# Moving the second batch's high halves and value copies from ScalarE to VectorE

**Profile.** How to read it: one execution, slowest core, us unless ns; L and a number is a source line. 1 busy time by engine, 2 the same in 40 slices (tenths; PEclk the granted TensorE clock), 3 DMA queues, 4 the chain that set the end, 5 groups by cost and what they waited for, 6 DMA issues and landing times.

```text
span 114.3 us, 3214 instructions; the slowest of 8 cores (113.8 to 114.3 us)
## 1 busy us (share of the span) xinstructions
PE 106.7 (93%) x1114; PEld 61.1 (53%) x1114; DVE 82.4 (72%) x329; ACT 88.7 (78%) x152; POOL 26.6 (23%) x47
## 2 busy tenths in 40 slices
PE   5989999999999999999999999999999999999930
PEld 2346565453243533543446464665586897688920
DVE  2666898603028449989656998989899889999940
ACT  4226999989999899899998999699644975585720
POOL 7556600000000003290013402000533056303100
PEclk9999999999999999999999999999999999999997
DMA  2895630146720000000000000000000000000140
GB/s 63 183 141 169 213 90 8 64 165 110 195 67 9 0 0 0 6 0 0 6 0 0 9 0 0 6 0 0 0 6 0 0 3 9 0 0 0 49 137 18
DMA packets 4852, 4.93 MB, mean 43 GB/s; under 512 B 480, under 2 KB 4576, under 8 KB 4832
## 3 DMA queue, kind: packets, MB, share of 16 engines
q1 hardware_dynamic: 4832, 4.68, 15.9%
HBM read 2.84 MB, written 1.84 MB: 41 GB/s over the span
## 4 chain that ended last, share of the span: by engine, by line
PE 82%; ACT 6%; DVE 3%; issue 3%; DMA 2%; POOL 1%; ACTq 0%; DVEq 0%
PE banks L815 26%; PE banks L797 15%; PE banks L902 4%; PE banks L917 4%; PE banks L828 4%; PE banks L710 4%; PE banks L866 4%; ACT e_buf L1061 4%; PE banks L844 3%; PE banks L859 3%; PE banks L721 2%; DMA x_all<-x 2%; PE banks L909 2%; PE banks L886 2%; PE banks L728 1%
## 5 line engine op out<-in xcount | busy, mean ns | idle before, releaser
L1061 ACT ACTIVATE e_buf<-banks 128x1024 f32<-128x1024 f32 x64 | 61.5, 1044 | 4.0 <-PE banks L797 3.7
L815 PE MATMUL banks<-e_buf,v_aug 128*32 128x256 f32 x512 | 35.1, 386 | 0.0
L606 POOL TENSOR_TENSOR rstd<-mean_var,minus_half 128x2 f32<-128x2 f32 (+2 forms) x18 | 12.7, 704 | 43.2 <-DVE mean_var L1093 43.1
L797 PE MATMUL banks<-rows 32*128 32x256 f16 x256 | 21.8, 273 | 0.3
L815 PEld LDWEIGHTS banks<-e_buf,v_aug 128*32 128x32 f32 x512 | 12.8, 109 | 12.3 <-issue 6.8
L797 PEld LDWEIGHTS banks<-rows 32*128 32x128 f16 x256 | 6.7, 92 | 19.1 <-ACT e_buf L1061 13.8
L613 DVE TENSOR_SCALAR xn<-x_all,mean_var,rstd 128x128 f32<-128x128 f32 x32 | 10.7, 372 | 1.2 <-POOL rstd L606 1.1
L1235 DVE COPY u_sb<-banks 128x512 f32<-128x512 f32 x8 | 5.5, 691 | 5.2 <-PE banks L815 5.1
L630 POOL TENSOR_TENSOR v_aug<-vd,v_aug 128x256 f32<-128x256 f32 x2 | 1.7, 882 | 30.4 <-DVE v_aug L1126 30.4
L1086 DVE BATCH_NORM_STATS2 stats<-x_all 128x6 f32<-128x128 f32 x32 | 7.8, 282 | 1.1 <-DMA x_all<-x 0.9
L710 PE MATMUL banks<-ident,xn 128*128 128x128 f32 x32 | 6.7, 294 | 0.3 <-DVE xn L613 0.2
(11 more groups left out here) (153 smaller groups left out, 177.6 us busy)
## 6 DMA issues: line engine op xcount, KB each, us to landing
rows<-halves_dram SPq DMA_DIRECT2D x10, 128.0 KB, 3.9
halves_dram<-hi SPq DMA_DIRECT2D x2, 256.0 KB, 2.4
halves_dram<-lo SPq DMA_DIRECT2D x2, 256.0 KB, 2.7
rest_in<-w_rest SPq DMA_DIRECT2D x1, 448.5 KB, 6.8
out<-x_all SPq DMA_DIRECT2D x3, 128.0 KB, 1.8
x_all<-x SPq DMA_DIRECT2D x2, 128.0 KB, 2.6
x_all<-x SPq DMA_DIRECT2D x1, 256.0 KB, 6.1
halves_dram<-hi SPq DMA_DIRECT2D x2, 128.0 KB, 2.5
```

The lines of the kernel that those rows point to most:

```text
L606: nc.gpsimd.tensor_tensor(rstd[:, N.i, b, tiles], mean_var[:, N.i, b, tiles, 1], minus_half[:, 0:len(ts)], ALU.pow).then_inc(N.pow_ready, 1)
L797: last = nc.tensor.matmul(s_buf[pair][:, h, r * u.width:(r + 1) * u.width], k16[own, u.b, q, (kt0 + r) * P:(kt0 + r + 1) * P], q16[own, u. ...
L815: last = nc.tensor.matmul(to[32 * h:32 * h + 32, at * u.width:(at + 1) * u.width], v_aug[:, u.b, kt, q * HQ + h, :], e_buf[:, n % E_BUFS, ...
L1061: nc.scalar.activation(e_buf[:, n % E_BUFS, 2 * pair:2 * pair + 2, :], s_buf[pair], ACT.Exp, scale=SCALE_A / SPLIT ** 2).then_inc(HA.exp_d ...
```

**Starting point.**

| what | before |
|---|---|
| time, median of 3 | 116.51 us (116.39 to 116.53) |
| the profiled execution's own time | 116.12 us |
| its span, slowest core (all cores) | 114.3 us (113.8 to 114.3) |
| TensorE (PE) busy | 106.7 us, 93% |
| ScalarE (ACT) busy | 88.7 us, 78% |
| VectorE (DVE) busy | 82.4 us, 72% |
| granted TensorE clock, die 0 / die 1 | 0.995 / 0.999 |
| share of PE in the chain that ended last | 82% |

**Task.**

```python
x = hidden_states                                   # (16, 512, 128)
n = layernorm(x)
qk = n @ qk_w.T + qk_b                              # queries and keys are the same
v = n @ v_w.T + v_b
qkh, vh = split(qk), split(v)                       # (b, 16 heads, 512, 8)
scores = einsum('bhqd,bhkd->bhqk', qkh, qkh) / sqrt(8)
scores = scores + ialsh_mask(qkh, hash_a)           # 0 where two hash bits agree, else -10000
x = x + merge(einsum('bhqk,bhkd->bhqd', softmax(scores), vh))
x = x + ffn(layernorm(x), W_r, W_k, W_v, mu_r, mu_k)
x = x + causal_attention(layernorm(x), Wq, bq, Wk, bk, Wv, bv)
x = x + ffn(layernorm(x), W_r, W_k, W_v, mu_r, mu_k)
```

**Patch.** In the second batch `hi` of piece 2 and the two copies of the values out of PSUM are done by VectorE, inside its own `pre_proj:2` and `pre_v:1`, in place of ScalarE. The two steps leave ScalarE's list; no other step changes its place in any list. `lo` (VectorE) and the squares (ScalarE) stay where they are.

```diff
--- before.py
+++ after.py
@@ -158,16 +158,16 @@ SCALAR_ORDER
-pair:0.0 pre_sel:1 pre_sel:2 pair:0.1 pre_sel:3 pair:1.0 pair:1.1 pair:2.0 pair:2.1 pair:3.0 pair:3.1 pre_proj:2
-pair:4.0 pre_v:1 pair:4.1 pre_sq:2 pair:5.0 pair:5.1 pair:6.0 pair:6.1 pair:7.0 pair:7.1 pair:8.0 pair:8.1 pair:9.0
+pair:0.0 pre_sel:1 pre_sel:2 pair:0.1 pre_sel:3 pair:1.0 pair:1.1 pair:2.0 pair:2.1 pair:3.0 pair:3.1 pair:4.0 pair:4.1
+pre_sq:2 pair:5.0 pair:5.1 pair:6.0 pair:6.1 pair:7.0 pair:7.1 pair:8.0 pair:8.1 pair:9.0 pair:9.1 pair:10.0 pair:10.1
...
@@ -1027,6 +1027,8 @@
                         nc.scalar.copy(xT_a[:, piece.b, piece.cols], bank_of(plan, step)[:, 0:piece.width]).then_inc(xT_at(p)[0], 1)
                 elif name == "pre_proj":
                     p, piece = step[1], PIECES[step[1]]
+                    if p == 2:
+                        continue
                     if p == 0:
                         act.wait_ge(w_256_ready, 1)
                     act.wait_ge(HA.qk_summed, p + 1)
@@ -1049,6 +1051,8 @@
                 elif name == "pre_v":
 
                     b = step[1]
+                    if b > 0:
+                        continue
                     for k in range(2):
                         act.wait_ge(HA.dots_ready, 2 * b + k + 1)
                         nc.scalar.copy(vd[:, b, 2 * k:2 * k + 2, :],
@@ -1169,6 +1173,11 @@
                         nc.vector.tensor_copy(xT_a[:, piece.b, piece.cols], bank_of(plan, step)[:, 0:piece.width]).then_inc(xT_at(p)[0], 1)
                 elif name == "pre_proj":
                     p, piece = step[1], PIECES[step[1]]
+                    if p == 2:
+                        dve.wait_ge(HA.hi_ready, p)
+                        dve.wait_ge(HA.qk_summed, p + 1)
+                        nc.vector.tensor_scalar(hi[:, piece.b, piece.cols], bank_of(plan, step)[:, 0:piece.width], b_256[:], None,
+                                                ALU.add).then_inc(HA.hi_ready, 1)
                     dve.wait_ge(HA.hi_ready, p + 1)
                     nc.vector.scalar_tensor_tensor(lo[:, piece.b, piece.cols], bank_of(plan, step)[:, 0:piece.width], b_256[:],
                                                    hi[:, piece.b, piece.cols], ALU.add, ALU.subtract).then_inc(HA.lo_ready, 1)
@@ -1210,6 +1219,10 @@
                                                 bank_of(plan, step, k)[:, 0:2 * VD].rearrange("p (t n) -> p t n", t=2)[:, :, D:VD],
                                                 attn_in[:, ATTN_VB + D:ATTN_VB + VD].unsqueeze(1).broadcast_to((P, 2, HEADS)),
                                                 ALU.add).then_inc(HA.dots_ready, 1)
+                        if b > 0:
+                            dve.wait_ge(HA.v_ready, 2 * b + k)
+                            nc.vector.tensor_copy(vd[:, b, 2 * k:2 * k + 2, :],
+                                                  bank_of(plan, step, k)[:, 0:2 * VD].rearrange("p (t n) -> p t n", t=2)[:, :, 0:D]).then_inc(HA.v_ready, 1)
                 elif name == "pre_dot":
                     b = step[1]
                     dve.wait_ge(HA.dots_ready, 2 * (b + 1))
```

More of the change, by code:

```diff
@@ L160 @@
 pre_norm:0 pre_xn:0 pre_norm:1 pre_turn:0 pre_xn:1 pre_proj:0 pre_turn:1 pre_sq:0 pre_sel:0 pre_proj:1 pre_sq:1 pre_v:0
-pair:0.0 pre_sel:1 pre_sel:2 pair:0.1 pre_sel:3 pair:1.0 pair:1.1 pair:2.0 pair:2.1 pair:3.0 pair:3.1 pre_proj:2
-pair:4.0 pre_v:1 pair:4.1 pre_sq:2 pair:5.0 pair:5.1 pair:6.0 pair:6.1 pair:7.0 pair:7.1 pair:8.0 pair:8.1 pair:9.0
-pair:9.1 pair:10.0 pair:10.1 pair:11.0 pair:11.1 pair:12.0 pair:12.1 pair:13.0 pair:13.1 pair:14.0 pair:14.1 pair:15.0
-pair:15.1 pair:16.0 pair:16.1 pair:17.0 pair:17.1 pair:18.0 pair:18.1 pair:19.0 pair:19.1 pair:20.0 pair:20.1 pair:21.0
@@ L165 @@
[L165 to L169, removed]
@@ L170 @@
-sq:F2.1 f_r:F2.1 relu:F2.2 sq:F2.2 f_r:F2.2 xt:F2.4 relu:F2.3 f_r:F2.3 sq:F2.3 relu:F2.4 sq:F2.4 f_r:F2.4
+pair:0.0 pre_sel:1 pre_sel:2 pair:0.1 pre_sel:3 pair:1.0 pair:1.1 pair:2.0 pair:2.1 pair:3.0 pair:3.1 pair:4.0 pair:4.1
+pre_sq:2 pair:5.0 pair:5.1 pair:6.0 pair:6.1 pair:7.0 pair:7.1 pair:8.0 pair:8.1 pair:9.0 pair:9.1 pair:10.0 pair:10.1
+pair:11.0 pair:11.1 pair:12.0 pair:12.1 pair:13.0 pair:13.1 pair:14.0 pair:14.1 pair:15.0 pair:15.1 pair:16.0 pair:16.1
+pair:17.0 pair:17.1 pair:18.0 pair:18.1 pair:19.0 pair:19.1 pair:20.0 pair:20.1 pair:21.0 pair:21.1 f_r:F1.0 pair:22.0
@@ new lines @@
+pair:22.1 pair:23.0 pair:23.1 pair:24.0 pair:24.1 pair:25.0 pair:25.1 pair:26.0 cv:0 cq:0 pair:26.1 pair:27.0 pair:27.1
+pair:28.0 pair:28.1 pair:29.0 f_r:F1.1 pair:29.1 pair:30.0 c_score:0.0 f_r:F1.2 pair:30.1 pair:31.0 pair:31.1
+c_score:0.1 pt:0.0 pt:0.1 cq:1 cv:1 cx:2 c_score:1.2 cq:2 xt:F1.3 cv:2 c_score:1.3 xt:F1.4 pt:1.2 relu:F1.3 sq:F1.3
+relu:F1.4 f_r:F1.3 c_score:2.0 f_r:F1.4 sq:F1.4 c_score:2.1 pt:1.3 pt:2.0 pt:2.1 cx:3 xt:F2.0 cq:3 cv:3 cx:4 cq:4
+c_score:3.2 cv:4 pt:3.2 xt:F2.1 c_score:4.3 relu:F2.0 sq:F2.0 xt:F2.2 pt:4.3 f_r:F2.0 relu:F2.1 xt:F2.3 sq:F2.1
@@ L171 @@
+f_r:F2.1 relu:F2.2 sq:F2.2 f_r:F2.2 xt:F2.4 relu:F2.3 f_r:F2.3 sq:F2.3 relu:F2.4 sq:F2.4 f_r:F2.4
 """
```

**Effect.** About level: a run takes 0.28% more time than it did.

| what | before | after |
|---|---|---|
| time, median of 20 runs each | 116.47 us | 116.78 us |
| ratio after / before, 95% interval | | 1.0028 (1.0014 to 1.0041) |
| the profiled execution's own time | 116.12 us | 117.16 us |
| spans of the eight cores | 113.8 to 114.3 us | 114.1 to 115.3 us |
| DVE busy, slowest core | 82.4 us | 84.2 us |

The change costs 0.3 us. The cores differ by up to 1.4 us in when their first steps begin, so stages are measured from the first pv step of each core. The sums of the first layer are copied out of PSUM eight times (`u_sb`), counted here from 0. The timelines are of core 3, whose first pv step comes at 20.54 us, against 20.58 in the rows shown of before.

A forecast was written before the change was run, and what follows sets the result against it. The prediction took TensorE to bound the kernel where the change acts, with ScalarE already waiting for it. 0 saved and 0 added gave 116.5 us, between 116.2 and 116.9.

The forecast's parts named there:

- ScalarE's freed 1.36 us turn into idle time in front of the exponential of pair 5.0: ScalarE, before the exponential at 24.64 us: 0.69 us of high halves and 0.67 us of copies become idle time; worth 0.
- VectorE takes the work with slack to spare: VectorE, batch 1: high halves end at 22.7 us, lo near 23.45; squares near 24.2, about 0.3 us before TensorE needs them.
- VectorE too slow: If VectorE's copies and high halves take 0.7 us longer, TensorE and the exponential wait 0.3 to 0.4 us: 116.9 us.
- The later store and fetch of batch 1 do no harm: Store and fetch of batch 1 start 1.3 us later, still 20 us before they are used; nothing added to the sum.
- Later ScalarE waits stay as they are: ScalarE's later waits do not change; a faster end needs the exponential at 24.64 us to move, which only TensorE's order could do.

**Why the prediction missed.**

The main cause, outright: the change took three instructions out of ScalarE's stream. A 0.31 us stop of ScalarE, which sits at a fixed place of that stream, moved with it from in front of a wait, where it was hidden, to between a met wait (one whose semaphore had been posted) and the exponential behind it, that of pair 11.1. It made the stretch between two copies of the sums 7.35 us in place of 7.05, and 0.26 us of that was left at the end of the exponentials. The kernel took 116.78 us against 116.47, ratio 1.0028 (1.0014 to 1.0041).

The prediction said 116.5 us, nothing saved and nothing added. Point by point:

- *ScalarE's freed 1.36 us turn into idle time in front of the exponential of pair 5.0.* Right. The idle time there and at the squares grew from 0.32 to 1.31 us (0.77 and 0.54), the exponentials of 4.0 and 4.1 came 0.57 and 1.08 us earlier, and that of 5.0 at the same time after the start of the stage, to 0.02 us.
- *VectorE takes the work with slack to spare.* Right. `hi` was to end near 22.7 us and `lo` near 23.45; they ended at 22.54 and 23.33, and the squares at 24.05, before TensorE asked for them. The risk that the prediction named, VectorE too slow, did not come.
- *The later store and fetch of batch 1 do no harm.* Right: with all of the moved work kept and two waits that are long met added to ScalarE, the kernel took 116.30 us beside 116.36 of the kernel before and 116.55 of the changed one. The kernel before with three waits left out of ScalarE and no work moved came to the same 89.45 us from the first pv step to TensorE's end as the changed kernel, 89.07 us being that of the kernel before.
- *Later ScalarE waits stay as they are.* Wrong, and here the prediction failed. It followed data and engines only and held an instruction taken off a waiting engine to be free. The idle time in front of one exponential, the thirteenth behind that of pair 5.0, grew from 0.16 to 0.46 us, though its scores came when they had. The sum had no term for it; the term is 0.30 us where it arises and 0.26 us at the last exponential.

That it is the place in the stream is shown from both sides. The kernel before, with three of ScalarE's redundant waits left out and no work moved, has the same stop at the same exponential and the same 7.35 us stage. The changed kernel with one such wait added has it no more there (7.05 us). Moving the high halves alone (one instruction fewer) put the stop at the exponential before, whose 0.26 us of delay was absorbed: 116.38 us, no loss. With two instructions fewer, whether by one added wait or by moving the value copies alone, that exponential was on time too, but a second stop showed in the last part, 0.33 us between a semaphore instruction's end and the scaling of the queries, and the way to TensorE's end took 89.36 and 89.32 us.

That the stop is the change from one block of instructions to the next is an inference, though the trace bears on it closely. It shows 8 KB transfers of the kind "instruction". In every kernel and on every core one begins 0.94 to 1.10 us (on four of the 64 cores 1.2 to 1.35 us) after ScalarE's recorded instruction 58 began, counted from 0, wherever that instruction lies in the work. That is behind the stop, which follows instruction 58 at once, so the stop is not the time of this transfer. A second stop lies 128 instructions behind the first. The Trainium skill, "Runtime: NRT & Kernel Launch", section "Instruction fetch mechanics", says that each engine's sequencer fetches the next page of instructions by its own DMA queue while it runs the current one, and that crossing a block's boundary is mostly hidden. The traces agree on the hiding: of the seven kernels only those where the boundary fell between a met wait and its operation lost time by it. By that page a block is 16 KiB, or 256 instructions; here the two stops were 128 apart and the transfers 8 KB, and the measurement decides.

Two things stay open. The kernel before and the changed one differ by 0.38 us from the first pv step to the end, and the path told here gives 0.26 of it. The rest lies in the last 27 us, which take about 27.18 or 27.33 us on single cores of the kernel before, and 27.24 (one core) or 27.33 us of the changed one. The traces show where the cores part: at one score step of the causal attention, which TensorE starts 0.28 us behind the transpose ahead of it, in place of 0.14 to 0.19 us, on three of eight cores of the kernel before and on seven of eight of the changed one, though its operands had been posted. The kernel before with three waits left out of ScalarE shows it on seven cores too, so the moved work is not needed for it. On the cores that have this stop TensorE's own 16 KB transfer of the kind "instruction" begins 14.68 us or more after the last copy of sums; on the others it begins at 14.41 us or earlier, or none is recorded. That points to TensorE's supply of instructions, but which is cause and which effect, and why it is more frequent with three ScalarE instructions fewer, was not tried. And the timed ratios are too coarse for the single steps: before with three waits fewer measured 1.0010 (0.9995 to 1.0025), which holds both no loss and most of the loss; the verdict on that kernel rests on its trace.

**What to carry to other kernels.**

When two engines run close to saturated and a change moves small instructions off one of them, count the instructions as well as their time: in this kernel the place of the stream at which the supply stops for 0.3 us shifted by as many steps as instructions were taken out; it was free in front of a wait that lasted longer, and could cost its length behind one. If a tuned kernel loses a few tenths of a microsecond far from the change, look for an operation that begins late though all its semaphores are posted, then add or drop one met wait ahead of it and see whether the stop moves. Judge changes of under half a per cent only after that, since the alignment can be worth as much as the change.

**What the runs showed of the hardware.**

- An operation of ScalarE that had waited began 0.04 to 0.05 us after the end of the semaphore instruction in front of it; at two places 128 instructions apart it took 0.35 and 0.33 us, on all eight cores alike.
- One step of TensorE began 0.14 us behind the start of the one before it on some cores and 0.28 us on others of the same execution, with its operands posted in both.
- The idle time in front of an instruction is put down to the last semaphore, though for 0.39 of 0.46 us the semaphore had been posted: the waits view named TensorE for a stop that was ScalarE's own.
- The first of the two `xn` operations of VectorE shown took 0.95 us before and 1.16 us after, beside 0.34 us for the second, and ran beside POOL's 128x512 addition (L671). It ended 0.08 us behind that addition in both, 0.30 us later after the change, although VectorE had begun it only 0.09 us later. Of the 32 such operations of that core before, one more took over 0.35 us (0.76 us), and it ended 0.09 us behind another addition of POOL. So VectorE seems to have been held until POOL was done; no run tried it.
- Copies of 128x256 values out of PSUM took 0.41 us each on VectorE, and the 128x512 high halves 0.74 us there against 0.69 us on ScalarE.
